# One more pair of product tiles split by ScalarE and VectorE, and joined products, in a three-layer field-interaction tower

## The diff under test

In layers 1 and 2 the tiles 10 and 11 are no longer a WHOLE group but an OWN group (FULL) in which both tiles are split: VectorE puts the product into own_prod, ScalarE casts both tiles, VectorE subtracts both, and TensorE makes six fp32r products. The group moves ahead of the tiles 8 and 9, and ORDER and the place of the subtraction (LOW_AFTER) follow. VectorE joins the products of two groups into one instruction where WITH_NEXT says so and the tiles lie side by side: layer 0's last two groups, two joins in layer 2, three in layer 1. The x0 loads for the two halves of the partitions become one DMA. The second hidden vector h2 takes the place of a part of h1. The diff, cut; what is left out is the arguments of the loads, and a one-element activation that writes y_sb in place of h2.

```diff
--- before.py
+++ after.py
@@ -39,23 +39,27 @@
 
 GROUPS = {
     0: [((LAST_0, SHORT_0), OWN), ((0, 1), SHARED), ((2, 3), WHOLE), ((4,), WHOLE)],
-    1: [((0, 1), SHARED), ((2, 3), WHOLE), ((4, 5), SHARED), ((6, 7), WHOLE), ((8, 9), SHARED),
-        ((10, 11), WHOLE), ((12, 13), SHARED), ((18, 19), OWN), ((14, 15), WHOLE), ((16, 17), WHOLE)],
+    1: [((0, 1), SHARED), ((2, 3), WHOLE), ((4, 5), SHARED), ((6, 7), WHOLE), ((10, 11), OWN),
+        ((8, 9), SHARED), ((12, 13), SHARED), ((18, 19), OWN), ((14, 15), WHOLE), ((16, 17), WHOLE)],
 }
 GROUPS[2] = GROUPS[1]
 
 ORDER = {
     0: [(0, "high"), (1, "high"), (0, "low"), (2, "whole"), (1, "low"), (3, "whole")],
     1: [(0, "high"), (1, "whole"), (0, "low"), (2, "high"), (3, "whole"), (2, "low"),
-        (4, "high"), (5, "whole"), (4, "low"), (6, "high"), (7, "high"), (6, "low"),
-        (8, "whole"), (7, "low"), (9, "whole")],
+        (4, "high"), (5, "high"), (4, "low"), (6, "high"), (5, "low"), (7, "high"),
+        (8, "whole"), (6, "low"), (7, "low"), (9, "whole")],
 }
 ORDER[2] = ORDER[1]
 
-LOW_AFTER = {0: {1: 0}, 1: {8: 7}, 2: {8: 7}}
+LOW_AFTER = {0: {1: 0}, 1: {6: 4, 9: 7}, 2: {6: 4, 9: 7}}
+
+FULL = (10, 11)
+
+WITH_NEXT = {0: (2,), 1: (0, 2, 8), 2: (2, 8)}
 REDUCE_AT = 7
 
-GATHERS_AFTER = {(0, 1): 3, (2, 6): 2, (1, 0): 1, (1, 2): 1, (1, 4): 1, (1, 6): 2}
+GATHERS_AFTER = {(0, 1): 3, (2, 6): 2, (1, 0): 1, (1, 2): 1, (1, 5): 1, (1, 6): 2}
 P_RING, HI_RING = 8, 4
 
 
@@ -82,6 +86,11 @@
         self.s, self.shared, self.own = s, shared, own
 
         self.at = {}
+
+    @property
+    def short(self):
+
+        return self.kind == OWN and self.tiles != FULL
 
     @property
     def split(self):
@@ -177,6 +186,13 @@
 
 def x_slot(chunk, t):
     return (TILES * chunk + t) % RING_X
+
+
+def with_next(p, g):
+
+    if g.i not in WITH_NEXT[p.layer]:
+        return False
+    return p.layer == 0 or x_slot(p.chunk, g.tiles[0]) + 4 <= RING_X
 
 
 def build(nc, ids, table, row0, first_row0, w0, w0_mirror, w12_whole, w12_plain, w12_own, bias0, bias1, bias2,
@@ -233,7 +249,8 @@
         x0_sb = h1[0:2 * FIELDS].rearrange("p a b -> p (a b)")
 
         first_x0_sb = [h1[32 * c:32 * c + 2 * FIRST_GATHERS].rearrange("p a b -> p (a b)") for c in range(PER_BLOCK)]
-        h2 = sb("h2", [128, TOP2 // 128, TOP_ROWS])
+
+        h2 = h1[:, 0:TOP2 // 128, :]
         eye_sb = sb("eye_sb", [128, 128])
 
         acc = ctx.enter_context(nc.psum_tensor("acc", [128, 2, COLS], f32))
@@ -382,14 +399,13 @@
                     sp.sem_inc(waited, 1)
                 c = Counts(section, j).chunk + rel
                 at, loaded = x_slot(rel, 4 * k), x0_loaded[rel % 2][k]
-                sp.dma_start(tiles_to(x0_rep, slice(0, KEPT), at, 4),
-                             fields_from(c, 4 * k, (0, KEPT), (0, 1), 4)).then_inc(loaded, 16)
+
                 n = 3 if k == 4 else 4
-                sp.dma_start(tiles_to(x0_rep, slice(KEPT, 128), at, n),
-                             fields_from(c, TILES + 4 * k, (0, KEPT), (0, 1), n)).then_inc(loaded, 16)
+                sp.dma_start(tiles_to(x0_rep, at, n),
+                             fields_from(c, 4 * k, (TILES, 2), (0, KEPT), n)).then_inc(loaded, 16)
                 if k == 4:
-                    sp.dma_start(x0_rep[KEPT:128, at + 3, :],
-                                 fields_from(c, SHORT_K, (0, KEPT), (0, 1))).then_inc(loaded, 16)
+                    sp.dma_start(x0_rep[:, at + 3, :],
+                                 fields_from(c, SHORT_K, (0, 2), (0, KEPT))).then_inc(loaded, 16)
 
             def used(section, j, rel, tiles):
 
@@ -545,6 +561,10 @@
 
                 dve.wait_ge(hi_ready, before.splits + g.s + 1)
                 p, hi = 2 * p_slot(section, g), 2 * hi_slot(section, g)
+                if g.tiles == FULL:
+                    nc.vector.tensor_tensor(prod_lo[:, p:p + 2, :], own_prod[:], prod_hi[:, hi:hi + 2, :].bitcast(f32),
+                                            ALU.subtract).then_inc(vector_lo_ready, 1)
+                    return
                 nc.vector.tensor_tensor(prod_lo[:, p, :], own_prod[:, 0, :], prod_hi[:, hi, :].bitcast(f32),
                                         ALU.subtract)
                 at = slice(32, 64) if g.phase.layer == 0 else slice(64, 128)
@@ -569,37 +589,45 @@
                 for p in section.phases:
                     c = before.chunk + p.chunk
                     loaded = set()
+                    made = 0
                     for g in p.groups:
-                        n = len(g.tiles)
-                        if p.layer == 0:
-                            if g.i == 0:
-                                dve.wait_ge(own_last_ready, c + 1)
-                                dve.wait_ge(last_loaded, 80 * (c + 1))
+                        if g.i < made:
+
+                            pass
+                        else:
+                            together = p.groups[g.i:g.i + (2 if with_next(p, g) else 1)]
+                            made = g.i + len(together)
+                            n = sum(len(x.tiles) for x in together)
+                            if p.layer == 0:
+                                if g.i == 0:
+                                    dve.wait_ge(own_last_ready, c + 1)
+                                    dve.wait_ge(last_loaded, 80 * (c + 1))
+                                else:
+                                    if g.i == 1:
+                                        dve.wait_ge(own_ready, c + 1)
+                                        dve.wait_ge(shifts_loaded, 16 * (c + 1))
+                                x = own_last if g.short else own[:]
+                                operand = shifts[:, g.tiles[0]:g.tiles[0] + n, :]
                             else:
-                                if g.i == 1:
-                                    dve.wait_ge(own_ready, c + 1)
-                                    dve.wait_ge(shifts_loaded, 16 * (c + 1))
-                            x = own_last if g.kind == OWN else own[:]
-                            operand = shifts[:, g.tiles[0]:g.tiles[0] + n, :]
-                        else:
-                            k = g.tiles[0] // 4
-                            if p.layer == 1 and k not in loaded:
-                                loaded.add(k)
                                 times = (0 if section is FIRST else STEPS // 2 * j) + p.chunk // 2 + 1
-                                dve.wait_ge(x0_loaded[p.chunk % 2][k], 16 * (3 if k == 4 else 2) * times)
-                            if g.i == 0:
-                                dve.wait_ge((x1_ready, x2_ready)[p.layer - 1], c + 1)
-                            x = (x1, x2)[p.layer - 1][:]
-                            at = x_slot(p.chunk, g.tiles[0])
-                            operand = x0_rep[:, at:at + n, :]
-                        if (free := p_free(section, g)) is not None:
-                            dve.wait_ge(step_done, before.steps + free + 1)
-                        if g.kind == OWN and (section is not FIRST or g.own > 0):
-                            dve.wait_ge(vector_lo_ready, before.own + g.own)
-                        slot = 2 * p_slot(section, g)
-                        to = own_prod[:] if g.kind == OWN else prod[:, slot:slot + n, :]
-                        nc.vector.tensor_tensor(to, x.unsqueeze(1).to_broadcast([128, n, COLS]), operand,
-                                                ALU.mult).then_inc(prod_ready, 1)
+                                for k in sorted({t // 4 for x in together for t in x.tiles}):
+                                    if p.layer == 1 and k not in loaded:
+                                        loaded.add(k)
+                                        dve.wait_ge(x0_loaded[p.chunk % 2][k], 16 * (2 if k == 4 else 1) * times)
+                                if g.i == 0:
+                                    dve.wait_ge((x1_ready, x2_ready)[p.layer - 1], c + 1)
+                                x = (x1, x2)[p.layer - 1][:]
+                                at = x_slot(p.chunk, g.tiles[0])
+                                operand = x0_rep[:, at:at + n, :]
+                            for free in (p_free(section, y) for y in together):
+                                if free is not None:
+                                    dve.wait_ge(step_done, before.steps + free + 1)
+                            if g.kind == OWN and (section is not FIRST or g.own > 0):
+                                dve.wait_ge(vector_lo_ready, before.own + g.own)
+                            slot = 2 * p_slot(section, g)
+                            to = own_prod[:] if g.kind == OWN else prod[:, slot:slot + n, :]
+                            nc.vector.tensor_tensor(to, x.unsqueeze(1).to_broadcast([128, n, COLS]), operand,
+                                                    ALU.mult).then_inc(prod_ready, len(together))
                         if g.i in LOW_AFTER[p.layer]:
```

(16 more changed lines are left out.)

## The program it belongs to

```python
e = jnp.stack([tbl_0[ids[:, 0]], ..., tbl_38[ids[:, 38]]], axis=1)   # (2048, 39, 16)
x0 = xk = e
for idx, (W, b) in enumerate([(w0, b0), (w1, b1), (w2, b2)]):
    z = jax.nn.relu(jnp.einsum('bhd,bkd,hks->bsd', x0, xk, W) + b[None, :, None])   # s = 128
    if idx != 2:
        xk = z[:, :64, :]
        direct.append(z[:, 64:, :])
    else:
        direct.append(z)
h = jnp.concatenate([jnp.sum(jnp.concatenate(direct, axis=1), axis=-1), dense_ctx], axis=1)
h = jnp.maximum(h @ W_top1 + b_top1, 0.0)
h = jnp.maximum(h @ W_top2 + b_top2, 0.0)
y = h @ W_top3
```

## Baseline

| | before |
|---|---|
| median of 3 runs (lowest to highest) | 2587.24 us (2563.74 to 2589.1) |
| profiled execution: its time, span | 2578.11 us, 2576.3 us |
| TensorE (PE) busy | 2431.9 us, 94% |
| VectorE (DVE) busy | 2069.6 us, 80% |
| GpSimd (POOL) busy | 1934.3 us, 75% |
| ScalarE (ACT) busy | 1214.4 us, 47% |
| mean granted TensorE clock | 0.987 |
| DMA: moved, mean rate | 507.19 MB, 197 GB/s |
| chain that ended last, by engine | POOL 28%, PE 28%, issue 22%, DMA 14% |

### Profiler output for the unedited kernel

The page is one execution under the profiler, slowest core; times in us unless marked ns, Lnnn a source line. Parts: engine busy times, 40 slices in busy tenths (PEclk is TensorE's granted clock), DMA queues, the critical chain, the costliest instruction groups (busy, mean ns, idle before and its releaser), DMA issues.

```text
span 2576.3 us, 30984 instructions
## 1 busy us (share of the span) xinstructions
PE 2431.9 (94%) x7772; PEld 1449.2 (56%) x7772; DVE 2069.6 (80%) x1994; ACT 1214.4 (47%) x1426; POOL 1934.3 (75%) x1208
## 2 busy tenths in 40 slices
PE   3899999999999999999999999999999999899998
PEld 1455555655555555555555555655556556566564
DVE  3788886888868988788887988888986988878884
ACT  1254554445444555444544454454544545445452
POOL 7587786888868878787877877877886878765553
PEclk9999999999999999999999999999999999999999
DMA  7999997999979999899998999979998899979990
GB/s 202 213 206 198 209 210 166 215 201 205 206 163 214 212 208 208 182 206 209 215 215 176 207 197 207 215 174 212 210 211 195 201 197 210 201 168 214 201 206 11
DMA packets 136193, 507.19 MB, mean 197 GB/s; under 512 B 31157, under 2 KB 49053, under 8 KB 90669
## 3 DMA queue, kind: packets, MB, share of 16 engines
q1 hardware_dynamic: 115965, 499.61, 87.3%
q0 software_dynamic: 20000, 5.16, 1.9%
q10 hardware_dynamic: 16, 0.01, 0.0%
HBM read 496.85 MB, written 7.82 MB: 196 GB/s over the span
## 4 chain that ended last, share of the span: by engine, by line
POOL 28%; PE 28%; issue 22%; DMA 14%; SPq 4%; DVE 3%; ACT 1%; POOLq 0%; DVEq 0%; ACTq 0%
POOL prod_lo L469 16%; PE acc L819 14%; POOL emb L452 12%; DMA shifts<-x_dram 9%; DMA x_dram<-h 4%; PE acc L843 4%; PE acc L827 3%; PE acc L829 3%; DVE prod L601 3%; SPq L372 2%; PE spare L777 1%; ACT prod_hi L704 1%; PE spare L775 1%; SPq L388 0%; SPq L385 0%
## 5 line engine op out<-in xcount | busy, mean ns | idle before, releaser
L469 POOL TENSOR_TENSOR prod_lo<-prod,prod_hi 128x1024 fp32r<-128x1024 f32 x562 | 1332.2, 2386 | 459.6 <-ACT prod_hi L704 454.9
L601 DVE TENSOR_TENSOR prod<-x,x_rep 128x1024 f32<-128x1024 f32 x1152 | 1334.8, 1216 | 154.5 <-PE acc L843 73.1
L819 PE MATMUL acc<-prod,w_whole 128*128 128x512 f32 x2944 | 1402.1, 597 | 0.3
L704 ACT CAST prod_hi<-prod 128x1024 fp32r<-128x1024 f32 x562 | 588.8, 1048 | 764.6 <-DVE prod L601 637.0
L819 PEld LDWEIGHTS acc<-prod,w_whole 128*128 128x128 f32 x2944 | 559.2, 191 | 422.1 <-issue 349.8
L843 PE MATMUL acc<-prod_lo,w_hi 128*128 128x512 f32 x1316 | 641.2, 556 | 35.4 <-POOL prod_lo L469 35.4
L827 PE MATMUL acc<-prod_hi,w_hi 128*128 128x512 f32 x1316 | 596.8, 454 | 71.4 <-ACT prod_hi L704 71.1
L452 POOL DMA_INDIRECT emb<-table,ids_sb x585 | 558.0, 954 | 137.7 <-issue 117.2
L829 PE MATMUL acc<-prod_hi,w_lo 128*128 128x512 f32 x1316 | 522.5, 397 | 0.0
L843 PEld LDWEIGHTS acc<-prod_lo,w_hi 128*128 128x128 f32 x1316 | 246.8, 191 | 293.1 <-issue 210.4
L601 DVE TENSOR_TENSOR prod<-x,shifts 128x1024 f32<-128x1024 f32 (+1 forms) x192 | 194.9, 1043 | 229.5 <-DMA shifts<-x_dram 195.4
(11 more groups left out here) (49 smaller groups left out, 663.9 us busy)
## 6 DMA issues: line engine op xcount, KB each, us to landing
x_rep<-x_dram SPq DMA_DIRECT2D x576, 512.0 KB, 19.2
shifts<-x_dram SPq DMA_DIRECT2D x64, 1280.0 KB
x_rep<-x_dram SPq DMA_DIRECT2D x64, 384.0 KB
own_last_sb<-x_dram SPq DMA_DIRECT2D x64, 256.0 KB
shifts<-x_dram SPq DMA_DIRECT2D x64, 256.0 KB
shifts<-x_dram SPq DMA_DIRECT2D x256, 64.0 KB
own_sb<-x_dram SPq DMA_DIRECT2D x64, 256.0 KB
emb<-table,ids_sb POOLq DMA_INDIRECT x585
```

Of the source, the lines that this page charges most:

```text
L469: nc.gpsimd.tensor_tensor(prod_lo[:, p:p + 2, :], prod[:, p:p + 2, :], prod_hi[:, hi:hi + 2, :].bitcast(f32), ALU.subtract).then_inc(pool_ ...
L601: nc.vector.tensor_tensor(to, x.unsqueeze(1).to_broadcast([128, n, COLS]), operand, ALU.mult).then_inc(prod_ready, 1)
L704: nc.scalar.copy(prod_hi[:, hi:hi + 2, :], src).then_inc(hi_ready, 1)
L819: last = nc.tensor.matmul(z, w_whole[:, k, :], prod[:, ring + i, :], start=first and i == 0, stop=final and i == len(g.tiles) - 1)
```

## On the chip

New time over old: 2.7741, so slower.

The changed kernel takes 7152.28 us (median of 4 runs, 7148.41 to 7160.1), against 2580.85 us: a ratio of 2.7741, with a 95% interval of 2.7582 to 2.7899.

A forecast was written before the change was run, and what follows sets the result against it. TensorE was taken to bound the kernel: 42 us saved there, a third lost in waits, left 28 us, so 2587 - 28 = 2559 us, between 2522 and 2592. VectorE's about 100 us more work was expected to fit into its waits.

The forecast's parts named there:

- VectorE's extra work: Per split pair, a 128x1024 subtraction of about 1.22 us, 156 us in all; joins return at most 54, leaving about 100.
- TensorE sets the pace: From 1200 to 1500 us TensorE, busy 289.15 of 300 us, was taken to bound the kernel, with little to spare elsewhere.
- The 42 us of TensorE: Splitting pair (10, 11) into six passes: 1.39 instead of 1.72 us, 128 times in two layers; a third lost in waits.
- The other side: Transfers set the chunk's period, shifts arrive no sooner, VectorE has 100 us more work: 2620 us; slower by over 1%: 0.12.

## Afterwards

### Why the prediction was wrong

**The missing term.** I predicted 2559 us, between 2522 and 2592, from a sum of TensorE's saving and VectorE's extra work. The sum had no term for the x0 loads, though the diff rewrites them as one transfer for both halves of the partitions, and that edit is the main cause of the measured 7152.28 us: alone in the kernel before it makes 7156.73 us, and the whole change with the two transfers put back takes 2593.13 us. The step that failed is this term, put at nothing without a reason. The joined transfer describes its source as 2 by 64 rows in place of 64, and its data then runs through two DMA engines instead of 16: each such load adds 3 increments to its semaphore instead of 16, and exactly two packets of the queue move at once for 85% of the time, where before 15 to 17 did for 77%. With the two dimensions exchanged, at the same bytes and count (the fields then lie on alternating partitions, and the products are of other pairs), the kernel takes 2471.13 us. The two transfers of before, only written as 4 by 16 rows, use four engines (5 increments, four packets at once) and take 4152.71 us, so it is neither the size nor the joining that costs. On two engines the 5120 KB of x0 need about 94 us of each chunk, where a chunk of the kernel before lasts 2576.3 / 64 = 40.3 us. The 94 us are an estimate: a chunk takes 111.8 us on two engines and 64.9 on four, and twice the difference is the time on two if the rest of a chunk is the same. SyncE's queue is held meanwhile (29.61 us by three loads of 1 MB, 2.32 us when they are spread), so the transfers behind are late as well.

The Trainium skill, "DMA: Bandwidth & Descriptors", in "Why a DMA increments its semaphore by 16 and not by 1", says that a transfer is spread over the largest number of engines, at most 16, that divides the slowest dimension (other than 1) of both its patterns, and that only the engines used report completion, the issuing sequencer adding the rest of the 16 itself. The traces agree: 16, 2+1 and 4+1 increments for a first dimension of 64, 2 and 4.

**TensorE sets the pace.** I read that from its 289.15 busy us of 300. That was only part of it: with nothing but the loads changed to one transfer over 16 engines with 64 first, the kernel before falls from 2574.51 to 2465.23 us, so some 109 us of its time came from the way its x0 loads were written. There TensorE is busy 1890 of 1900 us and holds 85% of the chain; in the kernel before it held 28%. The sign was the DMA share of 0.92 beside VectorE's 141.3 us of waiting for shifts in 2000 us.

**The 42 us of TensorE.** I priced the split of a pair of tiles at 0.33 us less, 128 times, and took a third of the 42 us as lost in waits. The price of one pass, 0.23 us, held, but all of the saving was lost: with the loads 64 first in both, the kernel takes 2471.13 us with the rest of the change and 2465.23 us without it. By the intervals from start to start TensorE's work falls by about 38 us in 1900 us, an estimate, and its waits grow by as much; its busy time, which hides short waits, falls by 16 us over the span. TensorE now waits for GpSimd's low parts (117.9 against 20.5 us before the weight load of that product, in 1900 us), whose number the change does not lower. What makes them late stays open: ScalarE, which feeds GpSimd, waits longer for VectorE's products than before (417.6 against 257.8 us).

**VectorE's extra work.** I added 156 us for the subtractions and took back at most 54 for the joined products, about 100 us in all. The subtraction was sized rightly (156.1 us measured). The joins were not: I compared the mean records of 512 and 1024 columns, which gave 146 ns a join, but records in a row overlap, and from start to start a join saves about 0.06 us. With the loads 64 first in both, VectorE's busy time goes from 2068.3 to 2202.0 us, 134 us more. Beside the loads this is a small error.

**The other side.** The strongest way to a slower kernel, as I saw it, was that the transfers set the chunk's period, and I put that at 2620 us. They did, but I held their speed as given and asked only what else would wait for it; the diff changed the speed itself.

### What to carry to other kernels

When a change rewrites a transfer's access pattern, read the first dimension of both sides: with 2 in front, transfers of the same bytes made this kernel 2.8 times slower, with 4 in front 1.6 times, and with 64 in front and one transfer for both halves 4% faster (there the weights still have to be laid out for the other pairs of fields). The profile's signs are a low DMA share beside an engine that waits for DMA, and single issues that stay in the queue for 10 to 18 us instead of 0.5. Price each hunk of a diff, also those that look like tidying; and ask of a saving on the busiest engine which other engine must keep up with it.

### What the runs showed that was not expected

Loads to half of the partitions cost the engines more than loads to all of them. From 400 to 2300 us the kernel before moves 201 GB/s at a DMA share of 0.92; with one load for both halves over 16 engines (64 first) it moves 210 GB/s at 0.58. In the trace's records the median packet of 8 KB in SyncE's queue takes 607 ns in the kernel before and 311 ns with the joined loads 64 first; with the two transfers of before over four engines it takes 309 ns, so a half alone does not make it slow. Whether it is 16 engines that share 64 partitions, or one row that all of them read at once, was not tried. In "Rules for kernel authors" of "DMA: Bandwidth & Descriptors", the Trainium skill advises one transfer of 128 partitions over two for disjoint halves, because both share the same engines. The trace agrees with the advice, and shows besides that each packet becomes about twice as fast.

TensorE also slows down when it starves. In the changed kernel the granted clock is 0.67 from 1200 to 1500 us, with TensorE busy 120 of 300 us. After 19.40 us of idleness its products run at the lower level, 1.2 GHz (granted clock 0.50 from 3022 to 3027 us), and then at the higher one, 2.4 GHz (1.00 from 3028 to 3031 us):

```profile
3020.43 0.80 PE L855 MATMUL acc<-prod_hi,w_hi 128*128 128x512 f32 x1 [19.40 <-ACT prod_hi L732]
...
3022.63 3.78 PE L847 MATMUL acc<-prod,w_whole 128*128 128x512 f32 x4 [0.98 <-DVE prod L629]
...
3028.14 1.88 PE L847 MATMUL acc<-prod,w_whole 128*128 128x512 f32 x4
```

Four records of the same work take 3.78 us and, 5.5 us later, 1.88. That comes with the late loads and is no second cause: the whole change with its loads 64 first has a mean granted clock of 0.997, and the joined loads alone, in the kernel before, bring it from 0.987 to 0.689.
